# Ten key and query transfers of attention's second tile moved from SyncE to GpSimd

## The edit

For the second tile of each attention stage, SyncE no longer issues the third group's transfers. GpSimd issues the two query and four of the key transfers behind its third slot of the first tile, and the other four key transfers behind its fourth. They count on the semaphore that the first tile's third group uses, and those who wait for them wait on that one.

```diff
@@ -813,7 +813,7 @@
 
     def placed(t, j):
 
-        return PLACED[j] * t if j == 2 else PLACED[j] * (t + 1)
+        return PLACED[j] * (t - 1) if j == 2 else PLACED[j] * (t + 1)
 
     def by_image(w):
 
@@ -979,7 +979,9 @@
 
         place_first(1, 1)
         first_residual(sp, 1)
-        place_rest(1, 1)
+        made(sp, 1, 1)
+        place_q(sp, 1, 1, 0, 0, s_pl[1])
+        place_q(sp, 1, 1, 1, TOK, s_pl[1])
         body(1, 1)
         with sp.Fori(0, 2) as i:
             body(2 * i + 2, 0)
@@ -1047,6 +1049,12 @@
         def body(t, u):
             for j in range(BLK):
                 slot(t, u, j)
+                if isinstance(t, int) and t == 0 and j == 2:
+                    made(pool, 1, 2)
+                    place_q(pool, 1, 2, 2, TOK, s_kp)
+                    place_k(pool, 1, 2, 2, 0, s_kp, range(2))
+                if isinstance(t, int) and t == 0 and j == 3:
+                    place_k(pool, 1, 2, 2, 0, s_kp, range(2, 4))
                 if clear and j == 0 and isinstance(t, int) and t == 1:
                     clear(pool)
 
@@ -1059,8 +1067,8 @@
             act.wait_ge(s_qk, 3 * t + j + 1)
 
             need(act, s_pl[j], placed(t - 1, j))
-            if j == 2 and isinstance(t, int) and t == 1:
-                act.wait_ge(s_kp, PLACED[2])
+            if j == 2 and isinstance(t, int) and 1 <= t <= 2:
+                act.wait_ge(s_kp, PLACED[2] * t)
             nc.scalar.activation(ks[:, j, :, 0], pq[:].rearrange("p (i n) -> p i n", i=2), ACT.Identity, bias=cols[:, j:j + 1]).then_inc(s_qkh, 1)
 
     def first_scalar(act, k):
@@ -1176,8 +1184,8 @@
 
             dve.wait_ge(s_qkh, 3 * t + j + 1)
             need(dve, s_pl[j], placed(t - 1, j))
-            if j == 2 and isinstance(t, int) and t == 1:
-                dve.wait_ge(s_kp, PLACED[2])
+            if j == 2 and isinstance(t, int) and 1 <= t <= 2:
+                dve.wait_ge(s_kp, PLACED[2] * t)
             nc.vector.scalar_tensor_tensor(out=ks[:, j, :, 1], in0=pq[:].rearrange("p (i n) -> p i n", i=2),
                                            scalar=cols[:, j:j + 1], in1=ks[:, j, :, 0].bitcast(F32), op0=ALU.add,
                                            op1=ALU.subtract).then_inc(s_qkl, 1)
@@ -1318,6 +1326,9 @@
                     need(pe, s_pl[k], placed(t, k))
                 if at_start(t):
                     pe.wait_ge(s_kp, PLACED[2])
+                if isinstance(t, int) and t == 1:
+                    pe.wait_ge(s_kp, PLACED[2] * 2)
+                if at_start(t):
                     ff.sums_read(pe, NT - 2)
             need(pe, s_ex, n)
             for g in range(3):
```

## What the kernel has to compute

```python
qkv = x @ w_qkv + b_qkv                      # [64 images, 64 tokens, 3*192]
q, k, v = split(qkv)                         # 12 heads of 16 channels
scores = einsum('bhqd,bhkd->bhqk', q, k) * 16 ** -0.5
o = einsum('bhqk,bhkd->bhqd', softmax(scores), v)
y = o @ w_proj + b_proj
```

## Baseline

| What | First attention | Second attention |
|---|---|---|
| First tile's first score matmul | 215.73 us | 561.75 us |
| SyncE issues the second tile's third group, first issue to end of last | 228.15 to 236.62 us | 574.61 to 583.13 us |
| TensorE waits for the third tile's input (at_x) in the first tile's fourth slot | 1.2 us | 3.0 us |
| That input's load begins | 228.01 us | 572.77 us |

### One profiled run, no edit

The page is one execution under the profiler, slowest core; times in us unless marked ns, Lnnn a source line. Parts: engine busy times, 40 slices in busy tenths (PEclk is TensorE's granted clock), DMA queues, the critical chain, the costliest instruction groups (busy, mean ns, idle before and its releaser), DMA issues.

```text
span 982.0 us, 21823 instructions
## 1 busy us (share of the span) xinstructions
PE 869.9 (89%) x7066; PEld 760.2 (77%) x7066; DVE 692.3 (70%) x1624; ACT 555.0 (57%) x932; POOL 352.7 (36%) x379
## 2 busy tenths in 40 slices
PE   6997999997999998798998879999998638999991
PEld 6986888876888887576786769998987527888891
DVE  5999756755767766645776558778888525888884
ACT  4433444556888878643444467777776116656540
POOL 0112100034555556411221346676677300333331
PEclk9998999999999999878999999999999659999996
DMA  7584685475466666516675664555541027667641
GB/s 299 182 290 176 243 336 202 162 205 139 96 163 163 162 160 194 164 65 237 241 267 194 170 166 110 145 144 143 144 110 51 28 95 264 234 218 274 200 168 37
DMA packets 114475, 172.86 MB, mean 176 GB/s; under 512 B 61984, under 2 KB 72544, under 8 KB 109536
## 3 DMA queue, kind: packets, MB, share of 16 engines
q1 hardware_dynamic: 92096, 118.37, 38.6%
q0 software_dynamic: 10944, 32.52, 9.3%
q10 hardware_dynamic: 11360, 21.04, 7.0%
HBM read 94.21 MB, written 40.85 MB: 138 GB/s over the span
## 4 chain that ended last, share of the span: by engine, by line
PE 45%; issue 17%; DVE 14%; DMA 10%; ACT 5%; POOL 5%; POOLq 2%; SPq 1%; DVEq 0%; ACTq 0%
DMA at_x<-y 4%; PE at_po L1395 4%; PE at_pt L1377 2%; DVE pe_xl L262 2%; DMA ff_x<-x 2%; POOL out L1629 2%; PE ff_hid L86 2%; PE at_sc L1327 2%; PE ff_hid L87 2%; PE at_sc L1336 2%; PE ff_hid L88 2%; PE ff_hid L89 2%; PE ff_acc L670 2%; PE ff_hid L90 2%; PE ff_acc L674 2%
## 5 line engine op out<-in xcount | busy, mean ns | idle before, releaser
L1024 POOL TENSOR_TENSOR at_el<-at_ee,at_eh 128x768 f16<-128x768 f32 x64 | 105.5, 1649 | 127.0 <-ACT at_eh L1130 64.7
L592 ACT ACTIVATE ff_g<-ff_hid,ff_bias 128x512 f32<-128x512 f32 x96 | 65.8, 688 | 102.6 <-PE ff_hid L90 100.2
L642 DVE CAST ff_gh<-ff_g 128x512 fp32r<-128x512 f32 x96 | 47.6, 496 | 63.8 <-ACT ff_g L592 62.9
L1218 DVE TENSOR_REDUCE at_mx<-at_sc 128x12 fp32r<-128x768 f32 x64 | 61.3, 958 | 34.6 <-PE at_sc L1329 33.1
L644 DVE TENSOR_TENSOR ff_gl<-ff_g,ff_gh 128x512 fp32r<-128x512 f32 x96 | 78.8, 821 | 3.3
L1395 PE MATMUL at_po<-all_vb,at_et 128*128 128x68 bf16 x1920 | 71.9, 195 | 5.8 <-DVE at_ot L1226 3.1
L1721 ACT ACTIVATE mo_g<-mo_hid,mo_w 128x512 f32<-128x512 f32 x60 | 41.1, 685 | 60.5 <-PE mo_hid L90 43.3
L1005 POOL TENSOR_TENSOR all_vb<-at_vt,at_one 64x576 bf16<-64x576 bf16 x64 | 73.1, 1141 | 3.7 <-ACT at_vt L1095 1.2
L1395 PEld LDWEIGHTS at_po<-all_vb,at_et 128*128 128x128 f16 x1920 | 66.1, 98 | 7.8 <-issue 7.0
L1839 PE MATMUL mo_acc<-mo_w,mo_gh 128*128 128x384 f32 x240 | 70.1, 363 | 0.0
L1327 PE MATMUL at_sc<-all_kb,all_q 128*128 128x256 f32 x192 | 59.9, 312 | 11.1 <-DMA all_kb<-at_ks 6.7
(11 more groups left out here) (289 smaller groups left out, 2875.0 us busy)
## 6 DMA issues: line engine op xcount, KB each, us to landing
mo_w<-expert_first SPq DMA_DIRECT2D x10, 1539.0 KB, 6.3
mo_w<-expert_second SPq DMA_DIRECT2D x10, 1248.0 KB, 8.5
ff_x<-x SPq DMA_DIRECT2D x16, 768.0 KB, 6.4
all_kb<-at_ks SPq DMA_DIRECT2D x368, 32.0 KB, 2.3
all_q<-at_ks SPq DMA_DIRECT2D x92, 128.0 KB, 3.5
pe_raw<-patches SPq DMA_DIRECT2D x7, 1536.0 KB, 6.9
at_res<-x ACTq DMA_DIRECT2D x14, 768.0 KB, 5.7
x<-pe_out POOLq DMA_DIRECT2D x8, 768.0 KB, 3.9
```

The source lines that it names most:

```text
L592: nc.scalar.activation(g[:, n % HB], hid[n % HB][:], ACT.Gelu_apprx_tanh, bias=bias[:, f:f + 1]).then_inc(s_g, 1)
L1024: nc.gpsimd.tensor_tensor(el[:, j % 2], ee[:, j % 2], eh[:, j % 2], ALU.subtract).then_inc(s_el, 1)
L1218: nc.vector.tensor_reduce(mx[:], s3, AX.X, ALU.max).then_inc(s_mx, 1)
```

## On the chip

The edit cost 1.9% of the run time.

The changed kernel took 1001.59 us in the median (996.38 to 1003.88), beside 982.25 us for the kernel before in the same runs: a ratio of 1.0187, with an interval of 1.0124 to 1.025. Timed a second time it took 1000.94 us beside 979.35, a ratio of 1.0234 (1.0208 to 1.026). One run of the kernel before, of 1101.94 us at a mean granted clock of 0.735, was in a slower state of the chip and is left out of that ratio. The changed kernel is slower by about 2%, 18 to 23 us.

The account below looks back on a forecast made before the run. TensorE's work was taken as back to back except at the first-to-second-tile edge, crossed twice, where lost time should reach the end. 7.5 + 8.7 - 1.5 + 1 = 15.7 us takes 979.4 to 995 us, range 989 to 1000.

Parts of the forecast that it names:

- the move ties ten transfers to GpSimd's order: First tile's third and fourth slots: six issues bring GpSimd to 239.0 us; the last key issue begins near 244.4.
- The landing of a key: Second tile's last key transfer, first attention: taken at the median of 2.8 us, landing near 247.2 us.
- First attention: Edge from first to second tile: last key lands near 247.2 us, 7.5 us after the earlier score start at 239.72.
- Second attention: Same edge, second stage: last key lands near 595.3 us, 8.7 us after the earlier score start at 586.62.
- 1.5 us were taken off: Second attention: input load may land sooner without SyncE's traffic, giving back perhaps 1.5 of TensorE's 3.0 us wait.
- One microsecond for the restart at a lower clock: TensorE at the edge: restarting after a longer idle may cost 1 us at a lower clock.
- The edge before: Kernel before: second tile's scores start at 239.72 us after a 2.05 us wait, and at 586.62 without waiting.

## Review

### Why the direction was right and the size too small

The main cause: the last four key transfers of the second tile leave late, because they stand in GpSimd's program order behind its fourth slot of the first tile, and TensorE can start no score matmul of the second tile without them. It waits 8.41 us for them in the first attention and 9.03 in the second, where it waited 2.05 us and not at all before. The stretch across this edge, from the first tile's first row maximum to the second tile's second one, grows by 7.3 us in the first attention and 10.8 in the second (means of two traces of each kernel): 18.1 us of the 18 to 23 measured. With SyncE issuing as before, and only those four keys held back until GpSimd's fourth slot was done, the kernel was slower by 2.18%, and its two stretches were 21.6 us longer: lateness alone makes a loss of this size. With all ten transfers issued by GpSimd behind its second slot, the wait for keys was gone and the loss 0.82%: GpSimd as the issuer is not the main cost. A smaller part, about 4 us in the experts' stage, goes with the change in the traces; its cause is not shown.

Point by point:

- The forecast said that the move ties ten transfers to GpSimd's order and puts four of them behind the fourth slot's work. The trace shows just this, with issues at 0.71 us for a query and 0.50 for a key, as forecast. The Trainium skill, "PSUM — Partial Sum Buffer", section "Engine vs sequencer instructions", says that GpSimd's queue is strictly first in, first out. The trace agrees: the low half starts at 240.52 us, where the sixth issue ends.
- The landing of a key was taken as 2.8 us; the median of the eight keys was 2.1. The Trainium skill, "DMA: Bandwidth & Descriptors", section "Anatomy of one DMA — SWDGE (gpsimd) path", gives a fixed cost of about 2.0 us for a transfer that GpSimd issues; the trace agrees with 2.1 us for 32 KB.
- First attention: the second tile's first score matmul was to start 7.5 us later. Counted from the first tile's first row maximum, it started 6.6 us later. This held, a little too high.
- Second attention: 8.7 us later was forecast from the keys alone, and 8.9 came, counted in the same way. This held.
- From this, 1.5 us were taken off, and that is the step that failed. They were to come back because the third tile's input, loaded beside SyncE's transfers, would land sooner without them, so that TensorE would wait less for it. In the changed kernel it did land sooner, 5.1 us after its issue in both traces (8.1 and 5.6 us in the kernel before), and the wait for it was gone (none and 0.3 us, where it was 3.0 and 0.6). But the edge gained nothing: TensorE waited 9.03 and 8.98 us for the keys instead. These follow GpSimd, which works from its third slot's low half to the last key's issue without a wait; from the start of that low half to the first score matmul it was 14.3 us in both traces. The forecast counted as a gain a wait that runs beside a longer one. With SyncE issuing the last four keys late TensorE still waited 3.5 us for the input, and the stretch was 42.15 us, beside 42.22 and 41.84 in the changed kernel.
- Nor is it shown that SyncE's traffic had slowed that input: with all ten transfers behind GpSimd's third slot it took 9.0 us, and TensorE waited 3.9.
- One microsecond for the restart at a lower clock was too little. From the second tile's first score matmul to its second row maximum the changed kernel took 0.7 us longer in the first attention and 2.0 in the second. In the second attention its granted clock was 0.50 of full speed, the lower level of 1.2 GHz, for the first 5 us of work in one trace and about 4 in the other, where the kernel before ran at 1.00 in both; in the first attention one trace of the kernel before had 0.50 there, too, from 240 to 242 us.
- The edge before was taken from one trace, and that one was slow there. In a second trace of the kernel before the row maxima across the edges lay 6.09 and 6.95 us apart, not 9.27 and 10.50. The whole stretch differs less, 30.10 and 29.42 us in the first attention, 31.80 and 30.58 in the second: the kernel before has room ahead of the edge that takes up a slow start of the tile.
- So the terms 7.5 + 8.7 - 1.5 + 1 = 15.7 us measured 6.6 + 8.9 + 0 + 2.7, 18.1 before rounding. The forecast of 995 us also started from 979.36, where the runs beside the changed kernel had 982.25 for the kernel before. The 1001.59 us lie 1.6 above the range of 989 to 1000; of the miss of 6.6 us, 2.9 is that base and 3.7 too small a cost. For the rest of the kernel the forecast had nothing.

What stays open: TensorE waits a further 3.3 to 3.7 us once in the experts' stage, for its input, in all four traces of kernels in which GpSimd issues these transfers in the second attention, and in none of the other four. From that stage's first transpose to the end of the span the four take 185.0 to 185.6 us, the other four 181.1 to 181.8: about 4 us. With these the edges' 18.1 us come to 22, beside 18 to 23 timed. In the first trace of the changed kernel this does not show in the span, as the routing ahead of the stage was 3.6 us shorter there. What causes the wait was not tried. With all ten behind the third slot, the edges cost 5.4 us, and with the experts' 4 some 9, where the timed runs lost 14 to 15; with the change in the first attention alone the edges cost 8.8 us and the timed runs lost 12 to 13. These differences are not explained.

### What to carry to other kernels

Before a transfer moves to an engine that computes, lay its issue into that engine's program order and ask what stands ahead of it: the landing follows from the end of that work, not from when the data was ready. Here the data was ready in the first tile's second slot; moving ten issues from SyncE, which computes nothing, to a working engine made the kernel slower in all three places that were tried. A wait that runs beside a longer one gives nothing back when it shrinks. And take the price of an edge from two traces where there is slack ahead of it: here one trace already held part of the wait that the change adds.

### What the runs showed that was not expected

- The input load that TensorE waits for at the end of the first tile goes with the pace of that tile, not with SyncE's transfers. In the second attention it took 8.0 to 9.0 us from issue to landing in the four traces whose first two row maxima are 5.4 to 6.8 us apart, and 5.1 to 5.9 in the four where they are 7.4 to 8.2 apart. The 9.0 us are from the kernel with all ten transfers behind GpSimd's third slot, the 5.1 from both traces of the changed kernel. Why a slower tile sees a faster load was not tried.
- In the kernels with GpSimd's issues in the second attention, a queue of instruction fetches moved 42 packets, where the others have 36 or 37. The page of the changed kernel:

```profile
q14 instruction: 42, 0.34, 0.1%
```

and TensorE's timeline in its experts' stage has the wait that the kernel before lacks:

```profile
900.28 1.97 PE L1835 MATMUL mo_tr<-mo_idf,mo_xt 128*128 128x128 f32 x8 [3.44 <-ACT mo_xt L1712]
```

The two go together in all eight traces; that one makes the other is not shown. The wait begins on SyncE, which starts that block's eight input loads (mo_xt) late. Its timeline in the changed kernel, with the block before:

```profile
863.10 0.34 SPq L1663 DMA_DIRECT2D mo_w<-expert_second  x1
866.56 10.22 SPq L1634 DMA_DIRECT2D mo_xt<-h  x8
877.70 0.35 SPq L1657 DMA_DIRECT2D mo_w<-expert_first  x1
878.86 0.34 SPq L1663 DMA_DIRECT2D mo_w<-expert_second  x1
885.45 12.66 SPq L1634 DMA_DIRECT2D mo_xt<-h  x8
```

From the start of the last weight load to that of the first input load it is 3.5 us in one block and 6.6 in the next, and the eight issues take 12.7 us there, not 10.2. Once in each of the four traces with the wait this is 6.6 to 7.4 us, and nowhere in the other four above 4. What holds SyncE up is not shown.
